# Another order of units, statistics and frequencies on VectorE, and five buffers for the projection weights, in a fused attention and FFN kernel

**Profile.** How to read it: one execution, slowest core, us unless ns; L and a number is a source line. 1 busy time by engine, 2 the same in 40 slices (tenths; PEclk the granted TensorE clock), 3 DMA queues, 4 the chain that set the end, 5 groups by cost and what they waited for, 6 DMA issues and landing times.

```text
span 3147.8 us, 58054 instructions; the slowest of 8 cores (3140.1 to 3147.8 us)
## 1 busy us (share of the span) xinstructions
PE 2952.8 (94%) x22472; PEld 2187.8 (70%) x22472; DVE 1272.4 (40%) x2579; ACT 898.1 (29%) x1188; POOL 246.6 (8%) x324
## 2 busy tenths in 40 slices
PE   6786887878999999999999999999999999999997
PEld 3332333335888688868886887788688868886884
DVE  6476776767431621351243216122521351243113
ACT  6365776675431201211121113111201211131110
POOL 7111121121110000000000000000000000000000
PEclk8898988889999999999999999999999999999999
DMA  8673777673684564456446445644564456446443
GB/s 281 177 218 106 216 217 215 183 203 127 213 250 135 174 225 149 134 184 216 150 134 231 167 150 158 227 148 135 174 224 152 133 186 212 154 136 221 160 153 108
DMA packets 203083, 561.68 MB, mean 178 GB/s; under 512 B 54336, under 2 KB 56384, under 8 KB 199232
## 3 DMA queue, kind: packets, MB, share of 16 engines
q1 hardware_dynamic: 163808, 414.30, 41.0%
q0 software_dynamic: 35840, 132.14, 12.6%
q10 hardware_dynamic: 3168, 11.54, 1.2%
HBM read 463.52 MB, written 85.98 MB: 175 GB/s over the span
## 4 chain that ended last, share of the span: by engine, by line
PE 84%; DVE 6%; issue 4%; ACT 3%; DMA 2%; SPq 1%; ACTq 0%; DVEq 0%; POOLq 0%; POOL 0%
PE pd L799 62%; PE pd L777 12%; PE pd L665 7%; DVE stats L1032 2%; ACT w8s L856 1%; ACT proj L851 1%; DMA xring<-x_extra 1%; PE pd L720 1%; DVE kv L1211 1%; DVE tern L1066 1%; SPq L472 1%; DMA wtmp<-Wmat 1%; PE pd L581 0%; PE pd L696 0%; DVE wsd L1052 0%
## 5 line engine op out<-in xcount | busy, mean ns | idle before, releaser
L799 PE MATMUL pd<-r0P,ring 128*128 128x256 f16 x14336 | 1566.3, 273 | 0.0
L799 PEld LDWEIGHTS pd<-r0P,ring 128*128 128x128 fp8e4 x14336 | 1402.7, 98 | 164.0
L985 ACT ACTIVATE snap<-pd,s_scales 128x512 f32<-128x512 f32 x384 | 263.5, 687 | 1463.8 <-PE pd L799 1462.3
L1331 DVE SCALAR_TENSOR_TENSOR r1P<-pd,s_scales,snap 128x512 f16<-128x512 f32 x128 | 96.1, 751 | 908.1 <-ACT snap L985 627.1
L777 PE MATMUL pd<-ring,r1P 128*128 128x512 fp8e4 x1792 | 390.2, 380 | 5.5 <-DVE r1P L1348 5.5
L777 PEld LDWEIGHTS pd<-ring,r1P 128*128 128x128 f16 x1792 | 175.8, 98 | 217.0 <-issue 8.5
L1331 DVE SCALAR_TENSOR_TENSOR b<-pd,s_scales,snap 128x512 f16<-128x512 f32 x128 | 96.0, 751 | 395.5 <-PE pd L799 391.8
L799 PE MATMUL pd<-xn_b,ring 128*128 128x256 f16 x2048 | 237.7, 274 | 7.7 <-ACT squares L949 7.7
L799 PEld LDWEIGHTS pd<-xn_b,ring 128*128 128x128 fp8e4 x2048 | 201.3, 98 | 32.8 <-issue 8.1
L856 ACT ACTIVATE w8s<-sums,s_scales 128x3072 fp8e4<-128x3072 uint8 x96 | 186.7, 1994 | 121.8 <-DVE sums L1092 121.8
L665 PE MATMUL pd<-xn_f,Ak 128*128 128x512 f16 x512 | 139.3, 434 | 85.0 <-ACT proj L851 85.0
(11 more groups left out here) (156 smaller groups left out, 1954.3 us busy)
## 6 DMA issues: line engine op xcount, KB each, us to landing
ring<-w1c SPq DMA_DIRECT2D x448, 512.0 KB, 3.7
ring<-w0c SPq DMA_DIRECT2D x224, 256.0 KB, 2.7
ring<-w2c SPq DMA_DIRECT2D x112, 512.0 KB, 5.2
raw<-kraw POOLq DMA_DIRECT2D x56, 512.0 KB, 5.3
xring<-x_extra SPq DMA_DIRECT2D x32, 512.0 KB, 7.4
w1c<-w8s POOLq DMA_DIRECT2D x32, 512.0 KB, 5.2
xa<-x_own POOLq DMA_DIRECT2D x32, 512.0 KB, 14.4
out<-xa POOLq DMA_DIRECT2D x32, 512.0 KB, 8.8
```

The costliest lines, as they stand in the source:

```text
L799: mm = te.matmul(bank[:, mi * 256:(mi + 1) * 256], ring[n % RING][:, at:at + 128], rhs, start=(opens and kt == 0 and mi == 0), stop=(close ...
L985: sc.activation(snap[i][q][:], banks[0][q], AF.Copy, scale=scale).then_inc(s_snap, 1)
L1331: v.scalar_tensor_tensor(dst[q], banks[bk][q], scale, snap[si][q][:], op0=OP.mult, op1=OP.add).then_inc(done, 1)
```

**Starting point.**

| | us |
|---|---|
| time, median of 3 runs | 3160.14 (3151.52 to 3162.5) |
| the profiled execution | 3149.38 |
| its span, slowest core (5) | 3147.8 |
| spans of the eight cores | 3140.1 to 3147.8 |
| TensorE busy, matmul | 2952.8 (94%) |
| VectorE busy | 1272.4 (40%) |
| ScalarE busy | 898.1 (29%) |
| GpSimd busy | 246.6 (8%) |

**Task.**

```python
xn = _layernorm(x, axis=-1)                      # x: (4, 8192, 1024) f32
x = x + attn(xn, Wk, bk, Wv, bv, Wq, bq) + ffn(xn, k0, k1, k2, s0, s1, s2)

def attn(x, Wk, bk, Wv, bv, Wq, bq):
    k = fft(x @ Wk.T + bk); v = fft(x @ Wv.T + bv); q = fft(x @ Wq.T + bq)   # over the features
    kv = cumsum(k * v, axis=1)                   # over the tokens
    queried = kv * conj(q)
    nrm = sqrt(sum(abs(queried) ** 2, axis=-1, keepdims=True))
    return real(ifft(queried / (1e-09 + nrm))) / sqrt(1024)

def ffn(x, k0, k1, k2, s0, s1, s2):              # k*: booleans, 2048x4096, 4096x4096, 4096x1024
    def dense(kb, x): return x @ where(kb, 1.0, -1.0)
    h = relu(s0 * dense(k0, concatenate([x, -x], axis=-1))) * 2
    h = relu(s1 * dense(k1, h)) * 2
    return s2 * dense(k2, h)
```

**Patch.**

- `wtmp` has five buffers instead of two; the three new ones lie where `xring0` to `xring5` lie. `W_BUF` says which part goes to which buffer. The loads of parts 5, 6, 3 and 4 are issued ahead of the first transposes, 7 behind them, the others behind the store of the transposed tile; six loads of own tokens follow the weights.
- The load of unit 0's raw weights waits for 7 folded parts instead of 12. VectorE prepares unit 0 ahead of the last two `lower_row`, and units 1 to 3 after products 0, 3 and 6 instead of 2, 5 and 8. The statistics of own tile 1 come after product 4 instead of ahead of all products; ScalarE's work follows that.
- Own tile 0: VectorE prepares units 4 and 5 ahead of the first frequencies, 6 and 7 behind the first and the second block, and does the statistics of tile 2 behind the third block instead of ahead of all.
- Own tiles 1 to 7: VectorE prepares two units ahead of the first block of frequencies, two behind it, the last behind the second block. Tiles with five units had it as two, one, one, and one behind the third block and the statistics. ScalarE converts at the evictions 5, 8, 11, 15, 19, as before, but a tile with four units does so at the first four of these instead of the last four.

```diff
+W_BUF = (0, 1, 2, 3, 4, 0, 1, 2, 3, 4, 2, 3)
+
+def w_before(n):
+    same = [m for m in range(n) if W_BUF[m] == W_BUF[n]]
+    return len(same), same[-1] if same else None
...
+    lw = layout("w", *[(8 * i, f"wtmp{i + 2}", [128, 8 * 256], F32, 8) for i in range(3)])
...
             elif t == 1:
-                sync.wait_ge(s_wsd, N_FOLD)
+                sync.wait_ge(s_wsd, 7)
...
         def load_w(n):
-            if n >= 2:
-                sync.wait_ge(s_wsd, n - 1)
-            sync.dma_start(wtmp[n % 2][:], Wmat.ap()[n]).then_inc(s_w[n % 2], 16)
+            if w_before(n)[0]:
+                sync.wait_ge(s_wsd, w_before(n)[1] + 1)
+            elif W_BUF[n] >= 2:
+                sync.wait_ge(s_xn, X_WIDE if W_BUF[n] > 2 else NST * NTC)
+            sync.dma_start(wtmp[W_BUF[n]][:], Wmat.ap()[n]).then_inc(s_w[W_BUF[n]], 16)
...
         load_w(2)
+        load_w(5)
+        load_w(6)
         load_w(3)
+        load_w(4)
         write_own(0)
+        transpose_own(0)
+        load_w(7)
+        store_transposed(0)
+        for n in range(8, N_FOLD):
+            load_w(n)
         for c in range(36, 42):
             load_x(sync, c)
-        load_w(4)
-        transpose_own(0)
-        load_w(5)
-        load_w(6)
-        store_transposed(0)
-        for n in range(7, N_FOLD):
-            load_w(n)
...
         evict_fold(10)
+        prepare_quarters(0)
         evict_fold(11)
         evict(CH_SCOL, scol[:], singles[CH_SCOL % 4][:, 0:NDK])
-        normalize(ln_own(1))
-        for u in range(4):
+        prepare(0)
+        for u in range(1, 4):
             prepare_quarters(u)
             prepare(u)
+            if u == 2:
+                normalize(ln_own(1))
...
         for i in range(24):
             evict_proj(0, i)
-            if i % 6 == 1:
+            if i in (1, 6, 13, 18):
                 prepare_quarters(4 + i // 6)
-            if i % 6 == 4:
+            if i in (4, 9, 15, 21):
                 prepare(4 + i // 6)
         for t in range(1, NST):
-            at = dict(zip((19, 15, 11, 8, 5), reversed(OWN_UNITS[t])))
+            at = dict(zip((5, 8, 11, 15, 19), OWN_UNITS[t]))
...
                 if u:
                     v.wait_ge(s_pa0, u)
+                    v.wait_ge(s_pd, u)
...
         halves(10)
         halves(11)
+        gram_done(v)
+        own(v.memset(t16[:], TC * GSCALE))
+        prepare(0)
         lower_row(1, 4, 0)
         lower_row(1, 1, 512)
-        gram_done(v)
-        own(v.memset(t16[:], TC * GSCALE))
-        statistics(ln_own(1))
...
-        prepare(0)
         for i in range(NDK + 1):
             products(i)
-            if i in (2, 5, 8):
+            if i in (0, 3, 6):
                 prepare(1 + i // 3)
+            if i == 4:
+                statistics(ln_own(1))
...
+        prepare(4)
+        prepare(5)
+        elementwise(0, 0)
+        prepare(6)
+        elementwise(0, 1)
+        prepare(7)
+        elementwise(0, 2)
         statistics(ln_own(2))
-        for mb in range(NMB):
-            prepare(4 + mb)
-            elementwise(0, mb)
+        elementwise(0, 3)
         for t in range(1, NST):
             units = list(OWN_UNITS[t])
-            if t < NST - 1:
-                prepare(units[-5])
-            prepare(units[-4])
+            for u in units[:2]:
+                prepare(u)
             elementwise(t, 0)
-            prepare(units[-3])
+            for u in units[2:4]:
+                prepare(u)
             elementwise(t, 1)
-            prepare(units[-2])
+            for u in units[4:]:
+                prepare(u)
             if t == NST - 1:
                 v.wait_ge(s_pa0, FIRST_UNITS)
...
             elementwise(t, 2)
             if t + 2 < NST:
                 statistics(ln_own(t + 2))
-            prepare(units[-1])
             elementwise(t, 3)
...
             if u == 0:
-                g.wait_ge(s_wsd, N_FOLD)
+                g.wait_ge(s_wsd, 7)
```

More of the change, by code:

```diff
@@ L246, in build_nc @@
     s_bias = sem("s_bias")
-    s_w = [sem(f"s_w{i}") for i in range(2)]
+    s_w = [sem(f"s_w{i}") for i in range(5)]
     s_xc = [sem(f"s_xc{i}") for i in range(10)]
@@ L400, in build_nc @@
     wsd, wtmp, trig, xn_x = [la["wsd0"], la["wsd1"]], [la["wtmp0"], la["wtmp1"]], la["trig"], la["xn_x"]
+    wtmp += [lw["wtmp2"], lw["wtmp3"], lw["wtmp4"]]
     sA = {p: la["A" + p] for p in "kvq"}
@@ L442, in load_x @@
             eng.wait_ge(s_xn, x_before(c)[1] + 1)
+        if X_WIDE <= c < X_WIDE + 6:
+            eng.wait_ge(s_wsd, 1 + max(n for n in range(N_FOLD) if W_BUF[n] == 2 + x_slot(c) // 2))
         eng.dma_start(xring[x_slot(c)][:], src.ap()[row:row + 128, :]).then_inc(s_xc[x_slot(c)], 16)
@@ L1046, in halves @@
         def halves(n):
-            w, o = wtmp[n % 2], wsd[n % 2]
-            v.wait_ge(s_w[n % 2], 16 * (n // 2 + 1))
+            w, o = wtmp[W_BUF[n]], wsd[n % 2]
+            v.wait_ge(s_w[W_BUF[n]], 16 * (w_before(n)[0] + 1))
             if n >= 2:
```

**Effect.** New time over old: 0.9611, so faster.

The changed kernel takes 0.9611 of the time of the kernel before (95% interval 0.9574 to 0.9649): with 3156.21 us before, that is 3033 us, 123 us less. Its profiled execution took 3036.45 us (before: 3149.38), with core spans of 3016.2 to 3034.4 us. The median over all its runs, 3183.82 us, holds runs in which the cores of one die had a granted clock of 0.82 to 0.90; the comparison leaves these out.

What follows compares the result with a forecast made beforehand. Each own tile was bounded by TensorE's 53.7 us at clock 0.89 and VectorE's 49.4 us, taken as 55.5 us with bank waits. Terms 65 + 3 + 15 + 5 = 88 us gave 3072 us, 8 times in 10 between 3038 and 3112.

Steps and rivals of the forecast that it cites:

- The main cause of the gain: Own tiles: ScalarE stands up to 11.7 us before the last unit's conversion, TensorE 11.2 us for banks; 74.3 us over six tiles.
- tiles 1 to 6: Six own tiles, each going from 66.4 to 55.5 us: 6 x 10.9 = 65 us.
- tile 7 and the wait at its end: The last own tile, with four units and no statistics: perhaps 3 us.
- tile 0: First own tile, same knot with heavier units: 17 us lost in a 40 us window and the like share behind; 15 counted.
- folding and products: Two projection weights arrive ahead of the transposes and the first unit leaves the start of the products: 5 us.
- The length of a tile: Per own tile TensorE's 53.7 us at clock 0.89 and VectorE's 49.4 us stay; with some bank waits, 55.5 us.
- The strongest way to the other side: DMA engines can't bring weights and tokens faster: tiles stay 66 us, folding held up 15 to 20, 3180 us; slower 0.03.

**Why the direction was right and the size was not.**

The prediction was 3072 us with a range from 3038 to 3112; the measured 3033 us lies below it. Its sum was 88 us; 123 us came. The mechanism was right; terms of the sum were too small, the first own tile's above all: counted at 15 us, it gave 33.9. With that one term right the sum would have been 107 us and the time 3053 us, inside the range.

**The main cause of the gain, as predicted.** In an own tile, VectorE prepared the last unit only behind the third block of frequencies and the statistics. ScalarE, which runs in order, stood before that unit's conversion, so it evicted no projections, and TensorE, with four banks, stood too, up to 11.2 us in a tile. Two experiments from opposite ends show it. With only this unit moved ahead of the third block, the kernel took 0.9767 of the time (74 us less), and TensorE's waits for evictions in tiles 1 to 6 fell from 77.3 to 17.9 us. With only this unit put back in the changed kernel, it took 0.9797 against 0.9611: 59 us went. By the lengths of tiles 1 to 7 the place is worth 63.3 and 60.8 us, of the 84.2 us that these tiles gained. The trace of before already had a part of it: tile 6, which has five units but no statistics, took 60.2 us where tiles 2 to 5 took 66.6. And in the three profiled kernels with the old order of the tiles, 23 of 24 cores took 265.7 to 266.7 us for tiles 2 to 5 (one took 269.3) while TensorE was busy there for anything from 207.6 to 236.0 us, at granted clocks of 0.80 to 0.91: the length did not follow TensorE, whose waits took up the difference.

**What failed: the sizes of the terms.**

| term | predicted gain, us | measured by stage, us |
|---|---|---|
| tiles 1 to 6 | 65 | 6.4 + 59.1 + 9.3 = 74.8 |
| tile 7 and the wait at its end | 3 | 9.4 |
| tile 0 | 15 | 33.9 |
| folding and products | 5 | 0.8 |

The measured column, from medians over the cores, adds up to 118.9 us; the other 4 us are well within the interval of the measured gain, 111 to 134 us.

*Tile 0* was the largest miss, 19 us, and the step that failed. The prediction took 17 us of idle TensorE from a window of 40 us, said "the like share behind it", and then counted 15. The stage was never measured as a whole: it lasted 78.5 us, with TensorE busy for 48.8. Of the 29.7 us that TensorE stood in it, 28.0 went, and its busy time fell by 5.7 us as the clock rose from 0.86 to 0.97. Most of this is the stage's own order: alone, in the kernel before, it shortens the tile by 27.3 us. Another 6.5 to 7.8 us come from the part on the folding and the products, a term that the prediction did not have: unit 3 used to be prepared behind the last product, and ScalarE converted it ahead of the first evictions of tile 0. It evicted the carry, which VectorE's first frequencies need, 8.5 us after the start of the tile; with only the folding and the products changed, 0.2 us after it.

*The length of a tile* was put at 55.5 us: TensorE's busy time of 53.7 us, read at a granted clock of 0.89, was taken as what stays, and some waits were added. Tiles 2 to 5 came to 207.2 / 4 = 51.8 us in the median. The slowest core of the changed kernel was busy there for 49.1 us a tile at 0.98. Between the slowest cores before and after, the busy time of the four tiles fell from 213.4 to 196.4 us with the same 897 and 898 matmuls; the idle time fell by 34.6 of the 51.6 us that they differ by. In the other direction, tile 1 gained 6.4 us and not the 10.9 counted: the statistics of tile 2 and the last frequencies of tile 0 now fall into it (119 VectorE instructions instead of 98), and VectorE is busy for 56.2 of its 59.6 us.

The Trainium skill (TensorE: Matmul & The Clock Gate, "A second HAM failure mode: psum-queue depth-cycling") tells of a kernel whose TensorE, pausing between groups of matmuls as it went through its PSUM banks, lost throughput to a swinging clock too. This case agrees in part: before against after, waits for banks fell and the clock rose from 0.88 to 0.98. But fewer waits alone did not do it: with only the last unit moved, the slowest core stood 7.4 us in these four tiles and its clock was 0.89. What raises the clock stays open.

*Tile 7* has four units. It gained 6 us more than expected. The prediction gave it 3 us for having one unit less and no statistics, but its last unit stood behind the third block of frequencies as in the others, and ScalarE's late conversion pushed the last inverse transforms back as well: TensorE's wait before the FFN (7.7 us, for ScalarE's squares) is gone in the changed kernel. Moving the last unit alone on VectorE, with ScalarE's conversion left at eviction 19, cut this wait to 3.5 us and gave 8.3 of the 9.4 us.

*Folding and products.* The prediction counted 5 us, without a loss in the products. Before against after, the folding is 8.2 us shorter and the products are 7.4 us longer, which leaves 0.8 us. That small number hangs on one execution, in which the old folding ran at a granted clock of 0.88; in the four other kernels that keep the old folding, at 0.76 or 0.77, tile 0 begins 4 to 7 us later than in two that have the new one, at 0.81 (228.1 to 231.3 against 224.4 and 224.7 us). So the 5 us are not refuted, but the lengthening of the products was missed. These are TensorE's waits in them, between 170 and 230 us, before and after:

```profile
PE pd L679 <- DVE prod L1167: 5.5, 4, 2.4
```

```profile
PE pd L696 <- DVE prod L1188: 8.5, 4, 3.8
```

VectorE now does the statistics of tile 1 after product 4 (203.5 to 209.5 us on the slowest core), within the loop that TensorE waits on; before, 4.0 of their 5.9 us lay ahead of the first product. TensorE's clock does not set the new length: it was 0.81 to 0.91 on the eight cores, and all took 54.7 to 56.0 us. Which of the moved pieces makes the rest was not tried alone. With only the changes to folding and products, the kernel took 0.9958 of the time, 13 us less, of which 7.8 us stand in tile 0.

**The strongest way to the other side** was that the DMA engines could not feed shorter tiles. They could: their busy share in tiles 2 to 5 went from 0.67 to 0.93, and the tiles became shorter all the same. But single cores do wait for transposed tokens. In the changed kernel the slowest core did so once, for 7.4 us, and its tiles 2 to 5 took 214.7 us where the median is 207.2; another core, 0.5 us faster, lost 10.6 us so. With the order of tiles 1 to 7 alone there was such a wait of 9.9 us on the slowest core. That kernel was no faster than the one with the last unit alone (0.9777 and 0.9767), though its tiles 1 to 7 were 19.0 us shorter in the median. The recorded spans show why: its median core took 3065.9 to 3074.3 us in its three comparable runs, against 3081.2 to 3085.9 us, but its slowest core was 7 to 26 us behind its median core, against 1 to 6 us. The slowest core decides the time, and there a late transfer or a lower clock on one core takes the gain away; which of the two did it in each run stays open.

**Do the parts add up?** Tiles 1 to 7 give 70 us alone, all tiles 99 us, everything 123 us. The folding part gives 13 us alone and, on top of the tiles, 14 us by stage or 24 us by the ratios; the intervals do not separate these. Tile 0 alone lengthened tile 1 from 66.1 to 70.3 us; with the new order of the later tiles this loss is gone (60.5 us).

**What to carry to other kernels.**

When an engine in the middle evicts for a fast one and also does side work, place the producer of the side work ahead of the last block that the fast engine's results gate, and not behind it: one line moved here was worth 74 us of 3160. Price such a change on whole stages, cut at points of the program, as length less the busy time at the full clock; a window of round numbers missed half of tile 0, and a busy time read at a lower clock is no floor. Look also at what the engine in the middle still has to do when a stage begins: one conversion left over from the stage before cost tile 0 about 8 us. And where the slowest core is the metric, read the spread of the cores beside the stages.

**What the runs showed of the hardware.**

The eight transposes of one tile, issued one behind the other on SyncE's queue, take 10 to 19 us there in nearly all tiles of the kernels profiled, and in some tiles much longer. Three of the groups of the slowest core of the changed kernel (start us, us, what):

```profile
228.97 11.13 SPq L485 DMA_TRANSPOSE xn_f<-xn_dram  x8
...
297.89 13.71 SPq L485 DMA_TRANSPOSE xn_f<-xn_dram  x8
...
354.59 26.51 SPq L485 DMA_TRANSPOSE xn_f<-xn_dram  x8
```

Among the groups of tiles 2 to 7, on eight cores in eight profiled executions, eight took 19.3 to 27.0 us. Three of them stood in kernels that prepare the last unit late, and TensorE did not wait for them. The other five stood in kernels with the new order of tiles 1 to 7, and on those five cores, and on no others, TensorE waited for transposed tokens in the own tiles, for 7.4 to 10.6 us in all. The load does not tell the long ones from the others: the DMA share was 1.09 during the group of 26.5 us, 1.06 during one of 14.1 us on the same core, and 1.14 during one of 12.3 us in the kernel before. What makes them long is not known.

The median from issue to landing of raw weights (512 KB) went from 6.0 to 7.9 us between 270 and 650 us on the slowest cores, as the DMA share of tiles 2 to 5 went from 0.67 to 0.93.
